# A ternary-weight gated feed-forward kernel: PSUM reads moved ahead, the value weight sum two jobs later, output weights loaded ahead of the last job, last output block by token tiles

## The diff under test

- VectorE reads a job's PSUM before it takes the last job's row maxima and clips output weights; ScalarE does silu or the absolute values before it sums value or output weights and rounds output weights.
- The value weight sum is due at job 27 instead of 25, its loads spread over 26 jobs instead of 25; the output weight sum is spread over 49 jobs instead of 50, and the quantizing of output weights ends four jobs sooner.
- The first two output weight tiles and first four hidden tiles are loaded while job 126 is at work (the four functions that load them move up, the same but for `a_hq`).
- Rounding h moves from VectorE (add and subtract a constant) to ScalarE; VectorE writes the scaled h as int32, ScalarE copies it to bf16.
- The last of the 16 output blocks runs one token tile after another, and each tile is normed and stored by itself.

```diff
-NVA = 25
+NVA = 27
 for _q in range(NH):
-    VAL_AT[_q * NVA // NH].append(_q)
+    VAL_AT[_q * (NVA - 1) // NH].append(_q)
 for _q in range(NH):
-    OW_AT[OWS + _q * 50 // NH].append(_q)
-    OW_AT[OWQ + _q * (NJ - 1 - OWQ) // NH].append(NH + _q)
+    OW_AT[OWS + _q * 49 // NH].append(_q)
+    OW_AT[OWQ + _q * (NJ - 5 - OWQ) // NH].append(NH + _q)
...
 def sp(e):
...
-        e.wait_ge(v_wq, NJ)
-        for q in range(NHS):
-            load_hs(q)
-        while oq_due < NH // 2:
-            store_oq(oq_due)
-            oq_due += 1
-        e.wait_ge(v_oq, NH)
-        load_ow(0)
-        load_ow(1)
+            if j == NJ - 2:
+                e.wait_ge(v_oq, NH)
+                load_ow(0)
+                e.wait_ge(v_wq, NJ)
+                for q in range(NHS):
+                    load_hs(q)
+                load_ow(1)
         store_h(NH - 1)
...
 def pe(e):
...
+                if d == 4 * NG - 1:
+                    for t in range(4):
+                        for kt in range(NH):
+                            q = g * 16 + kt // 4
+                            w = d * 4 + kt // 16
+                            if t == 0 and kt % 16 == 0:
+                                e.wait_ge(d_ow[w % NOW], slot_count(w, NOW))
+                            mm = e.matmul(
+                                ps[:, t * 512:(t + 1) * 512],
+                                hq[q % NHQ][:, kt % 4, t * 128:(t + 1) * 128],
+                                owb[w % NOW][:, kt % 16, :],
+                                start=(kt == 0), stop=(kt == NH - 1))
+                        mm.then_inc(p_lastz, 1)
+                    break
...
                     if n == 0:
-                        e.wait_ge(v_hq, q + 1)
+                        e.wait_ge(a_hq, q + 1)
...
 def dve(e):
...
-            if j >= 1 and JOBS[j - 1][0] == V_:
-                take_max(v - 1)
+            last_v = v - 1
             if j == NVA - 1:
                 value_sums()
             if j == OWQ - 1:
                 out_w_sums()
-            if j >= 1:
-                for n in OW_AT[j - 1]:
-                    if n >= NH:
-                        clip_ow(n - NH)
...
             e.wait_ge(p_job, j + 1)
...
+                if v:
+                    e.wait_ge(v_h, v)
                 e.tensor_tensor(sg[b][:, :], ps[:, :], srow[:, :],
                                 ALU.mult).then_inc(v_ev, 1)
...
+            if j >= 1 and JOBS[j - 1][0] == V_:
+                take_max(last_v)
+            if j >= 1:
+                for n in OW_AT[j - 1]:
+                    if n >= NH:
+                        clip_ow(n - NH)
...
-            e.tensor_tensor(hs[q % NHS], hs[q % NHS],
+            e.tensor_tensor(hs[q % NHS].bitcast(I32), hs[q % NHS],
                             shrow[:, g * 512:(g + 1) * 512].unsqueeze(1)
-                            .to_broadcast([128, 4, 512]), ALU.mult)
-
-        def round_h(q):
-            if q > 0:
-                scale_h(q)
...
-            e.tensor_scalar(hq[q % NHQ][:, :, :], hs[q % NHS],
-                            MAGIC, MAGIC, ALU.add, ALU.subtract
-                            ).then_inc(v_hq, 1)
+                            .to_broadcast([128, 4, 512]), ALU.mult
+                            ).then_inc(v_hs, 1)
...
+                if d == 4 * NG - 1:
+                    norm_last(t)
+
+        def norm_last(t):
+            nm = col(C_T + 12 + t)
+            zt = zb[(NT - 4 + t) % NZ]
+            e.drain()
+            e.tensor_reduce(nm, zs[:, 4 * t:4 * t + 4], AX.X, ALU.add)
+            e.drain()
+            e.tensor_single_scalar(nm, nm, -INV_D, ALU.mult
+                                   ).then_inc(v_mean, 1)
+            e.wait_ge(a_zs, NT - 4 + t + 1)
+            e.tensor_scalar(zt[:, :], zt[:, :], nm, col(C_T + 20 + t),
+                            ALU.add, ALU.mult).then_inc(v_out, 1)
...
 def act(e):
...
+        def round_h(q):
+            e.wait_ge(v_hs, q + 1)
+            if q == 0:
+                e.wait_ge(p_job, NJ)
+            if q >= NHQ:
+                old = q - NHQ
+                e.wait_ge(p_ch, ((old // 16) * 4 + 3) * 16 + old % 16 + 1)
+            e.activation(hq[q % NHQ][:, :, :], hs[q % NHS].bitcast(I32),
+                         AF.Copy).then_inc(a_hq, 1)
...
             if j + 3 < NJ:
                 round_w(j + 3)
-            for q in VAL_AT[j]:
-                e.wait_ge(d_vs[q % 4], slot_count(q, 4))
-                e.activation(vst[q % 4][:, :], vst[q % 4][:, :], AF.Abs,
-                             accum_out=acc_w[1][:, q:q + 1]
-                             ).then_inc(a_vabs, 1)
-            for n in OW_AT[j]:
...
             mat, i = JOBS[j]
...
+                    if n == 3:
+                        round_h(0)
...
+            for q in VAL_AT[j]:
...
+            for n in OW_AT[j]:
...
+        for q in range(1, 16):
+            round_h(q)
         for g in range(NG):
-            e.wait_ge(v_mean, g + 1)
+            if g + 1 < NG:
+                for c in range(16):
+                    round_h((g + 1) * 16 + c)
             for t in range(4):
                 s = 4 * g + t
+                e.wait_ge(v_mean, g + 1 + (t if g == NG - 1 else 0))
```

More of the change, by code:

```diff
@@ L253, in build_program @@
     v_hs = sem("v_hs")
-    v_hq = sem("v_hq")
     v_z = sem("v_z")
@@ L268, in build_program @@
     a_oq = sem("a_oq")
+    a_hq = sem("a_hq")
     a_zs = sem("a_zs")
@@ L286, in build_program @@
     p_ch = sem("p_ch")
+    p_lastz = sem("p_lastz")
     def col(i, n=1):
@@ L388, in load_sg, with load_x1, load_hs, load_ow @@
             e.dma_start(sg[1][:, :], sg_scr[k, :, :]).then_inc(d_sg, 16)
+        def load_x1(g, t):
+            n = 4 * g + t
+            if n >= NZ:
+                e.wait_ge(st_out[n % NZ], 16 * (n // NZ))
+            e.dma_start(zb[n % NZ][:, :], x1_scr[n, :, :]
+                        ).then_inc(d_x1[n % NZ], 16)
+        def load_hs(q):
+            if q >= NHS:
+                e.wait_ge(a_hq, q - NHS + 1)
+            g, c = q // 16, q % 16
+            if g == 0:
+                done = 1 + max(VORDER.index(i) for i in range(4 * c, 4 * c + 4))
+                for i in range(2):
+                    e.wait_ge(st_h[i], 16 * ((done + 1 - i) // 2))
+            e.dma_start(hs[q % NHS][:, :, :],
+                        h_scr[4 * c:4 * c + 4, :, g * 512:(g + 1) * 512]
+                        .rearrange("k p t -> p k t")
+                        ).then_inc(d_hs[q % NHS], 16)
+        def load_ow(w):
+            if w >= NOW:
+                e.wait_ge(p_ch, 4 * (w - NOW) + 4)
+            else:
+                for i in range(2):
+                    e.wait_ge(st_oq[i], 16 * 4 * (w + 1))
+            b = w % 4 * 8
+            e.dma_start(owb[w % NOW][:, :, :]
+                        .rearrange("p (b k) d -> p b (k d)", k=2),
+                        oq_scr[b:b + 8, :, w // 4 % 4]
+                        .rearrange("b p k d -> p b (k d)")
+                        ).then_inc(d_ow[w % NOW], 16)
+        def store_out(n):
+            e.wait_ge(v_out, n + 1)
+            e.dma_start(out_h[n * 128:(n + 1) * 128, :], zb[n % NZ][:, :]
+                        ).then_inc(st_out[n % NZ], 16)
         e.wait_ge(p_y, NT)
@@ L956, in take_z @@
                 zt = zb[s % NZ]
-                if t == 0:
+                if d == 4 * NG - 1:
+                    e.wait_ge(p_lastz, t + 1)
+                elif t == 0:
                     e.wait_ge(p_ch, 16 * (d + 1))
@@ L993, in dve @@
         scale_h(0)
-        e.wait_ge(p_job, NJ)
-        round_h(0)
         take_last(3)
@@ L999, in dve @@
         for q in range(1, 6):
-            round_h(q)
+            scale_h(q)
         e.wait_ge(p_mt, 2)
@@ L1013, in dve @@
                         for c in range(4):
-                            round_h((g + 1) * 16 + c)
+                            scale_h((g + 1) * 16 + c)
                     if n == 3:
                         for c in range(4, 16):
-                            round_h((g + 1) * 16 + c)
+                            scale_h((g + 1) * 16 + c)
                 take_z(g, n)
-            norm(g)
+            if g + 1 < NG:
+                norm(g)
     def act(e):
@@ L1117, in act @@
                 v += 1
+            for q in VAL_AT[j]:
+                e.wait_ge(d_vs[q % 4], slot_count(q, 4))
+                e.activation(vst[q % 4][:, :], vst[q % 4][:, :], AF.Abs,
+                             accum_out=acc_w[1][:, q:q + 1]
+                             ).then_inc(a_vabs, 1)
+            for n in OW_AT[j]:
+                if n < NH:
+                    sum_ow(n)
+                else:
+                    round_ow(n)
+        for q in range(1, 16):
+            round_h(q)
         for g in range(NG):
-            e.wait_ge(v_mean, g + 1)
+            if g + 1 < NG:
+                for c in range(16):
+                    round_h((g + 1) * 16 + c)
             for t in range(4):
                 s = 4 * g + t
```

(1 more changed line is left out.)

## The computation

```python
def bit_linear(x, w, b):
    gamma_x = clip(max(abs(x), axis=-1, keepdims=True), 1e-05)
    x_dq = clip(round(x * 127.0 / gamma_x), -128, 127) * gamma_x / 127.0
    gamma_w = clip(mean(abs(w)), 1e-05)          # over the whole matrix
    w_dq = clip(round(w / gamma_w), -1, 1) * gamma_w
    return einsum('bsd,hd->bsh', x_dq, w_dq) + b

# u: (4, 4096, 2048), hidden 8192
y = butterfly(u @ W_b_rank @ W_b_state) @ W_c_rank @ W_c_model + D_vec * u
x = layernorm(u + y)
gate = silu(bit_linear(x, gate_w, gate_b))       # 2048 -> 8192
val = bit_linear(x, val_w, val_b)                # 2048 -> 8192
x = layernorm(x + bit_linear(gate * val, out_w, out_b))   # 8192 -> 2048
```

## Where the time went without the edit

| | us |
|---|---|
| median of 3 runs | 3115.41 (3113.65 to 3116.44) |
| profiled execution, its own time | 3112.92 |
| its span on the slowest core | 3111.1 |
| PE busy | 2965.2 (95%) |
| DVE busy | 1262.2 (41%) |
| ACT busy | 1115.0 (36%) |
| DMA | 240 GB/s on average |

### Its profile

One profiled execution on the slowest core, in us unless ns is written; L12 is line 12 of the kernel. 1 busy time (PEld: TensorE's weight loads), 2 busy tenths in 40 slices (PEclk: granted clock), 3 DMA queues, 4 the chain that ended last, 5 costly groups with the idle time before them and its releaser, 6 DMA issues.

```text
span 3111.1 us, 32949 instructions; the slowest of 8 cores (3091.3 to 3111.1 us)
## 1 busy us (share of the span) xinstructions
PE 2965.2 (95%) x13516; PEld 1389.7 (45%) x13516; DVE 1262.2 (41%) x994; ACT 1115.0 (36%) x870; POOL 72.6 (2%) x20
## 2 busy tenths in 40 slices
PE   7899699997999999999999999999799999999997
PEld 3555344443444444444444444444344444444443
DVE  3344422222354444444555655555803405306201
ACT  3666456664444444444444544444000100100101
POOL 0222100000000000000000000000000000000000
PEclk8777699998999999999999999999899999999998
DMA  7999799997778787787788788784946737628521
GB/s 239 311 326 301 232 298 322 332 333 242 224 247 248 241 261 242 253 260 243 240 277 276 272 284 276 239 261 165 318 140 198 235 116 241 219 95 278 177 72 68
DMA packets 187717, 746.94 MB, mean 240 GB/s; under 512 B 12336, under 2 KB 78192, under 8 KB 115184
## 3 DMA queue, kind: packets, MB, share of 16 engines
q1 hardware_dynamic: 187568, 744.85, 73.6%
HBM read 598.00 MB, written 146.80 MB: 239 GB/s over the span
## 4 chain that ended last, share of the span: by engine, by line
PE 83%; DMA 9%; ACT 2%; DVE 2%; issue 2%; SPq 1%; DVEq 1%; POOL 0%; ACTq 0%; POOLq 0%
PE pA L632 26%; PE pB L632 26%; PE pB L664 14%; PE pA L664 14%; DMA wst<-gw 4%; DMA os<-vw 3%; PE pA L551 1%; PE pA L547 1%; DMA hb<-vw 1%; PE pB L524 1%; ACT wst L1035 1%; DMA wst<-h_scr 0%; DMA os<-ow 0%; DVE cols L728 0%; ACT junk L1051 0%
## 5 line engine op out<-in xcount | busy, mean ns | idle before, releaser
L632 PE MATMUL pA<-X,wq 128*128 128x512 bf16 x4096 | 898.3, 380 | 9.7 <-DVE wq L803 4.9
L632 PE MATMUL pB<-X,wq 128*128 128x512 bf16 x4096 | 896.5, 379 | 0.9 <-DVEq L792 0.7
L632 PEld LDWEIGHTS pA<-X,wq 128*128 128x128 bf16 x4096 | 401.5, 98 | 495.9 <-issue 15.8
L632 PEld LDWEIGHTS pB<-X,wq 128*128 128x128 bf16 x4096 | 400.9, 98 | 485.2 <-issue 3.7
L1128 ACT ACTIVATE junk<-zb,cols 128x2048 bf16<-128x2048 f32 x16 | 32.0, 2002 | 874.3 <-DVE cols L974 873.2
L1062 ACT ACTIVATE wst<-wst,cols 128x2048 int32<-128x2048 f32 x128 | 254.1, 1987 | 17.7 <-DVEq L784 17.7
L1067 ACT ACTIVATE os<-os 128x2048 f32<-128x2048 f32 x64 | 122.3, 1911 | 368.3 <-DMA os<-ow 368.3
L1075 ACT ACTIVATE os<-os,cols 128x2048 int32<-128x2048 f32 x64 | 128.2, 2003 | 326.0 <-DMA os<-ow 325.9
L664 PE MATMUL pA<-os,hq 128*128 128x512 fp8e4 x1024 | 227.9, 385 | 17.5 <-DMA os<-oq_scr 11.6
L937 DVE TENSOR_TENSOR wst<-wst,park 128x2048 f32<-128x2048 f32 x64 | 146.3, 2287 | 205.3 <-DMA wst<-h_scr 204.9
L664 PE MATMUL pA<-owb,hq 128*128 128x512 fp8e4 x1024 | 222.5, 379 | 0.0
(11 more groups left out here) (122 smaller groups left out, 1766.3 us busy)
## 6 DMA issues: line engine op xcount, KB each, us to landing
os<-ow SPq DMA_DIRECT2D x128, 1024.0 KB, 10.8
wst<-gw SPq DMA_DIRECT2D x124, 1024.0 KB, 11.8
wst<-vw SPq DMA_DIRECT2D x64, 1024.0 KB, 7.8
h_scr<-hb SPq DMA_DIRECT2D x64, 1024.0 KB, 12.9
wst<-h_scr SPq DMA_DIRECT2D x64, 1024.0 KB, 12.0
os<-vw SPq DMA_DIRECT2D x32, 1024.0 KB, 16.6
hb<-vw SPq DMA_DIRECT2D x32, 1024.0 KB, 16.7
os<-oq_scr SPq DMA_DIRECT2D x32, 1024.0 KB, 5.9
```

Of the source, the lines that this page charges most:

```text
L632: mm = e.matmul(ps[:, n * 512:(n + 1) * 512], wq[j % NWQ][:, k, :], X[:, k, n * 512:(n + 1) * 512], start=(k == 0), stop=(k == NK - 1))
```

## Timing with the edit

The edit saved 1.3% of the run time.

| | before | after |
|---|---|---|
| median us | 3114.53 (4 runs, 3109.83 to 3116.44) | 3073.84 (4 runs, 3071.29 to 3075.76) |
| ratio | 1 | 0.9869 (95% interval 0.9853 to 0.9885) |
| profiled span, slowest core | 3111.1 | 3069.6 |
| mean granted clock of that core | 0.956 | 0.964 |

The kernel is 40.7 us faster. Times and ratios here leave out the executions, which came now and then whatever the kernel, in which one die of the chip showed a lower clock than the other. In a row of the timeline, the bracket at the end is how long the engine stood idle before the row and what ended that; PEld is TensorE's loading of weights, and SPq is SyncE issuing DMA transfers.

What follows compares the result with a forecast made beforehand. TensorE was taken to bound the kernel over most of the span, with losses in a few waits. Four gains, 15 + 3 + 10 + 10 = 38 us, led from 3115.4 to about 3077 us, range 3066 to 3092.

Steps and rivals of the forecast that it cites:

- The value sum: TensorE's 22.3 us wait for the value weight sum shrinks by 15 us to about 7, DMA still ending it.
- The output sum: TensorE's 4.6 us wait for the output weight sum falls to about 1.5 with a job more: 3 us gained.
- Into the output layer: Output layer's start: weights land before the last job ends, the 11.6 us wait becomes some 4; 10 us counted.
- The end: After TensorE's last matmul, 20.8 us: three of four norm steps and PSUM reads run under matmuls; gain 10 us.
- The way to the other side: Saturated stretch: value buffers freed late, DMA in bursts, 2 us more per job over 27 jobs, about 3130; slower: chance 0.02.

## Afterwards

### Why the prediction was right

The forecast was 3077 us (3066 to 3092), as the sum of four gains, 38 us in all; the kernel took 3073.84 us against 3114.53 before, ratio 0.9869. Each gain was forecast from the slowest core of one profiled execution before. Below, the measured value is first that between the slowest cores before and after, then the median over the eight cores. The errors of the four terms cancel in part, which is luck: on the slowest cores they are 1.5, 3.9, -2.1 and 0.4 us and the sum is off by 3.7, in the medians 5.5, -1.9, -3.4 and 0.5, and the sum is off by 0.7.

**Main cause.** The largest part of the gain, 16 us of 41, is that the value weight sum is needed two jobs later. With the kernel before and only this moved, the time was 0.9948 of before (16.2 us less); with the changed kernel and only this put back it was 0.9923 of before instead of 0.9869 (16.8 us more). TensorE's wait for the sum fell from 22.3 to 6.3 us, and from 23.0 to 5.0 in the median over the cores.

- **The value sum, forecast 15 us with a wait of 7 left: 16.5 and 20.5 measured, 6.3 and 5.0 left.** The reasoning by bytes held: the DMA engines run at a share of 0.98 to 1.00 and 322 to 336 GB/s on every core from 500 to 720 us, so what delays the sum is the bytes ahead of it, and two more jobs cover more than that with 27.6 us of matmuls. But the count of bytes seems too high. The forecast put four transfers of 1.05 MB, 12.6 us, ahead of the sum. The loads are spread over 26 jobs where it was 25, so only one more job's weight tile and gate store, 6.3 us, stand ahead of the last value load. The sum came 11.0 us later on the slowest cores, and 7.0 to 8.3 later in the median of the cores of four kernels with this due date and order (its time counted from the start of the first job); with the old order on VectorE and ScalarE it was 9.5 and 10.3. So the delay lies between the two counts, nearer to the lower one in the new order, and what it has above 6.3 us stays open. With the new order, the sum due at job 25 and the loads over 24 jobs, it came 5.9 us sooner than before, again one job's two transfers. The Trainium skill, "DMA: Bandwidth & Descriptors", section "Where 436 GB/s comes from", puts the limit of one core's traffic with HBM at some 358 GB/s. The rates here over 220 us are 0.90 to 0.94 of it; in a short stretch, 743 to 757 us of the changed kernel, the slowest core moved 391 GB/s, so here the figure holds for the mean and not for every moment.
- **The output sum, forecast 3 us: 6.9 and 1.1 measured.** On the slowest cores the term was too small. The wait of 4.6 us is gone, and with a drain and a tiny matmul it is 1.2 instead of 5.9 us from the last matmul of one job to the first of the next. The rest is clock, which the term left out: the job behind the long wait took 15.9 us (1502.36 less 1486.45) at a granted clock of 0.86, and 13.8 at 1.00 after the short one. For the other cores the term was too large: seven of the eight waited 0 to 2.5 us for this sum before. No run changed this part alone.
- **Into the output layer, forecast 10 us: 7.9 and 6.6 measured.** The first wait went from 11.6 to 5.7 us, and block 0 from 69.4 to 67.4. With the output weights quantized and loaded late again the wait was 16.4 us, ended by their DMA, and the time 14.6 us above the changed kernel, so the early weights are what counts. How much of that is the earlier quantizing, the earlier asking, or output weights going ahead of hidden tiles stays open. The forecast of a 4 us wait was low: ScalarE's rounding of the first tile sits behind the last eviction, and the wait is 5.7 on every core. With the rounding on VectorE it was 3.45 us, but block 0 took 5.3 us more (3.4 in the median), and the kernel's time can't be told from the changed one. The clock loss stayed: 0.84 in the first 16 us of the block, before and after.
- **The end, forecast 10 us: 10.4 and 10.5 measured.** From the last matmul to the end 20.9 us became 10.4. (ScalarE's steps are 2.82 us apart by their rows and not 2.83, and the 20.8 us of the forecast count from the first PSUM read; neither moves the sum.) With the last block put back alone it was 21.0 us and the kernel 9.7 us slower. The matmuls of the block take 55.4 us in either order.
- **Reading PSUM first brought nothing that shows,** as no term of the sum counted on it. With the old order put back alone the ratio was 0.9862 (0.9821 to 0.9903), and the first 28 jobs took 1 to 2 us longer in the median of the cores. TensorE waited for evictions for 4.2 us before and 3.1 after on the slowest cores, and 0 to 4.5 before and 0 after on the others.
- **The way to the other side,** ScalarE's later sums making DMA run in bursts and every gate job wait 2 us more, did not come: DMA stayed at a share of 0.99 to 1.00 from 480 to 720 us, and TensorE was busy 99.47 of 100 us from 600 to 700 us, where it was 95.81 before. On the other seven cores it was 97.8 to 100 before and 99.5 or more after.

### What to carry to other kernels

- When DMA is full and a consumer waits for the end of a stream, count the bytes ahead of it. Putting the deadline off by one step of compute pays when the step's own bytes take less time than its matmuls: here 7 to 11 us of bytes against 27.6 of matmuls. Count only the bytes that are asked for ahead of the last one needed: here one job's and not two, 6.3 us of the 7 to 11 measured.
- Compare two traces by the same points of the program and take differences. Four places held all of the 41.5 us here. Then do it on every core: the 6.9 us at one of the places were the slowest core's alone, 1.1 in the median, and two kernels whose slowest cores had the value sum within 0.3 us of each other lie 5.9 us apart in the median.
- Undoing one part at a time separates the parts that work from those that come along: here the new order of work on two engines is in the diff and, as far as can be measured, not in the time.

### What the runs showed of the hardware that was not expected

**A wait costs twice, and shortening it doesn't give the second part back.** The granted clock in the first job or the first 16 us after a wait, of the kernel before (busy us by stretch: PE, PEld, DVE, ACT, POOL, then clock, DMA share, GB/s):

```profile
746.60:762.10 15.50, 15.50 (x65) 6.66 (x66) 3.45 (x3) 3.99 (x2) 0.00 (x0) 0.89 0.43 136
1486.50:1502.00 15.50, 15.50 (x63) 6.58 (x64) 8.02 (x4) 3.80 (x2) 0.00 (x0) 0.86 0.45 148
2191.90:2208.30 16.40, 16.40 (x64) 6.94 (x65) 5.40 (x5) 0.00 (x0) 0.00 (x0) 0.84 1.00 328
```

and of the changed kernel:

```profile
757.60:773.30 15.70, 15.65 (x63) 6.66 (x65) 3.43 (x3) 5.96 (x3) 0.00 (x0) 0.87 0.48 156
1465.40:1479.20 13.80, 13.70 (x62) 6.26 (x65) 5.78 (x3) 3.80 (x2) 0.00 (x0) 1.00 0.52 183
2162.80:2179.10 16.30, 16.30 (x64) 6.88 (x65) 9.59 (x5) 6.38 (x5) 0.00 (x0) 0.84 1.00 305
```

After 22.3 us and after 6.3 us of waiting the job runs at 0.89 and 0.87 and takes some 2 us more; after 11.6 and 5.7 us the clock is 0.84 both times; only where the wait shrank from 4.6 to 1.1 us did the clock stay at 1.00 and 2.1 us came back. A clock between the two levels of 1.2 and 2.4 GHz is a mean here, as the weight loads of the job after the longest wait show:

```profile
746.55 0.14 PEld L632 LDWEIGHTS pB<-X,wq 128*128 128x128 bf16 x2 [0.80 <-issue]
...
746.97 0.15 PEld L632 LDWEIGHTS pB<-X,wq 128*128 128x128 bf16 x1 [0.28 <-issue]
747.39 0.15 PEld L632 LDWEIGHTS pB<-X,wq 128*128 128x128 bf16 x1 [0.28 <-issue]
...
749.95 11.80 PEld L632 LDWEIGHTS pB<-X,wq 128*128 128x128 bf16 x55 [0.28 <-issue]
```

Until 749.95 us they are 0.43 us apart, and from there some 0.215 (11.80 over 55). So 3.4 us went at half speed and cost 1.7 us, which is by how much this job (15.49 us) is longer than 13.81. After the other two waits before, the half speed lasted 4.3 and 5.5 us and cost 2.1 and 2.7. The Trainium skill, "TensorE: Matmul & The Clock Gate", Part 1, says that the low clock is the default and activity releases it; these rows agree, each stretch at the low clock following an idle TensorE and ending while it is busy.

**SyncE can be held for many us by issuing alone.** In the changed kernel the first output weight load took 0.38 us to issue, the hidden tiles' four loads behind it 6.88 us, and the second output weight load 2.48 us. With both asked for behind the hidden tiles, in the run with late output weights, the two took 10.99 us, in a stretch where the DMA engines were full (share 1.00 at 292 GB/s from 2153 to 2164 us). A full DMA isn't enough for that. In the kernel before, at a share of 0.99 to 1.00, single issues took 0.33 us and two in a row 3.36:

```profile
706.88 0.33 SPq L379 DMA_DIRECT2D sg_scr<-park  x1
...
710.18 0.33 SPq L345 DMA_DIRECT2D wst<-vw  x1
710.60 0.40 SPq L374 DMA_DIRECT2D hb<-vw  x1
711.08 3.36 SPq L374 DMA_DIRECT2D os<-vw  x2
```

In these rows the long issues are those behind several others; what sets their length was not tested. It holds up what comes next: in the run with late output weights SyncE came to its next transfer, a store, only at 2163.91 us, 11.1 us after it had begun on the two loads.

**A full DMA moves TensorE's loss about.** With the value sum due at job 25, the kernel before waited 22.3 us at the sum and 4.2 us for evictions ahead of it; the changed kernel with that due date waited 9.8 us there and 9.4 for evictions in the jobs ahead. In the median of the eight cores that is 10.7 and 6.0 us, where it was 23.0 and 0.5.
